# First group's experts ahead of the shared units, and later projections moved up into the first batch's maxima

**Trace summary.** How to read it: one execution, slowest core, us unless ns; L and a number is a source line. 1 busy time by engine, 2 the same in 40 slices (tenths; PEclk the granted TensorE clock), 3 DMA queues, 4 the chain that set the end, 5 groups by cost and what they waited for, 6 DMA issues and landing times.

```text
span 237.5 us, 4492 instructions
## 1 busy us (share of the span) xinstructions
PE 211.6 (89%) x1538; PEld 120.8 (51%) x1538; DVE 159.9 (67%) x354; ACT 135.9 (57%) x278; POOL 98.7 (42%) x187
## 2 busy tenths in 40 slices
PE   7997999889899989999899999986788999999970
PEld 7754754354445555546454555653434555555530
DVE  6689686479579899989993223663594365565644
ACT  2996266678777878777778874221524333434330
POOL 8888950244247669573956084042000002020203
PEclk9998559999979999999999999999999999999996
DMA  5471770243134100018000630000000260731011
GB/s 164 133 203 44 187 287 10 59 105 97 46 88 107 49 6 4 8 30 330 6 3 7 217 142 0 3 0 4 0 0 3 91 266 0 265 132 44 3 34 55
DMA packets 10422, 19.19 MB, mean 81 GB/s; under 512 B 1952, under 2 KB 7008, under 8 KB 9760
## 3 DMA queue, kind: packets, MB, share of 16 engines
q1 hardware_dynamic: 8976, 17.06, 22.4%
q10 hardware_dynamic: 1040, 1.05, 1.3%
q0 software_dynamic: 384, 0.79, 1.2%
HBM read 12.80 MB, written 1.11 MB: 59 GB/s over the span
## 4 chain that ended last, share of the span: by engine, by line
PE 64%; DVE 17%; ACT 9%; issue 5%; POOL 2%; ACTq 1%; POOLq 0%; DVEq 0%
PE ring L819 14%; PE pv_bank L845 11%; PE max_bank L981 8%; DVE top L656 4%; ACT probs_mem L554 4%; PE max_bank L828 3%; PE sum_bank L981 3%; PE ring L799 3%; PE ring L801 3%; PE ring L800 3%; DVE hid L769 2%; PE pv_bank L853 2%; DVE stats L780 2%; PE sum_bank L900 2%; PE misc_bank L900 1%
## 5 line engine op out<-in xcount | busy, mean ns | idle before, releaser
L656 DVE TENSOR_REDUCE top<-max_bank 128x2 f32<-128x512 f32 x128 | 80.9, 681 | 12.8 <-PE max_bank L828 12.7
L554 ACT ACTIVATE probs_mem<-ring 128x512 f32<-128x512 f32 x128 | 70.2, 597 | 20.3 <-PE ring L819 18.7
L819 PE MATMUL ring<-qstack,kstack 32*128 32x256 f32 x256 | 46.0, 338 | 6.4 <-ACT probs_mem L554 4.2
L828 PE MATMUL max_bank<-kstack,qstack 32*128 32x256 f32 x256 | 45.7, 349 | 1.2 <-DVE top L656 0.9
L819 PEld LDWEIGHTS ring<-qstack,kstack 32*128 32x128 f32 x256 | 29.5, 192 | 26.5 <-ACT probs_mem L554 14.5
L845 PE MATMUL pv_bank<-probs_mem,v 128*18 128x256 f32 x512 | 41.4, 396 | 0.4 <-ACT probs_mem L554 0.4
L629 ACT ACTIVATE xt<-ring 128x512 f32<-128x512 f32 x32 | 19.1, 597 | 35.2 <-PE ring L801 35.2
L769 DVE TENSOR_TENSOR hid<-xt,gates_mem 128x512 f32<-128x512 f32 x32 | 21.9, 689 | 22.3 <-ACT xt L629 22.2
L981 PE MATMUL max_bank<-hid,wf 128*128 128x512 f32 x60 | 31.8, 612 | 2.1 <-DVE hid L769 1.5
L828 PEld LDWEIGHTS max_bank<-kstack,qstack 32*128 32x128 f32 x256 | 29.1, 198 | 6.0 <-DVE top L656 1.9
L799 PE MATMUL ring<-yt_hi,wf_lo 128*128 128x512 f32 x40 | 30.7, 767 | 0.0
(11 more groups left out here) (211 smaller groups left out, 320.8 us busy)
## 6 DMA issues: line engine op xcount, KB each, us to landing
gates_mem<-gate_scratch SPq DMA_DIRECT2D x4, 2048.0 KB, 7.7
kstack<-gates_mem SPq DMA_DIRECT2D x36, 64.0 KB, 2.1
qstack<-gates_mem SPq DMA_DIRECT2D x24, 64.0 KB, 2.1
wf<-w_ffn_dram SPq DMA_DIRECT2D x1, 1408.0 KB, 7.4
xs<-x_dram SPq DMA_DIRECT2D x4, 256.0 KB, 5.6
xt<-x_t_dram SPq DMA_DIRECT2D x3, 256.0 KB, 4.3
qstack<-gates_mem POOLq DMA_DIRECT2D x12, 64.0 KB, 2.6
out_dram<-xs SPq DMA_DIRECT2D x3, 256.0 KB, 2.3
```

The costliest lines, as they stand in the source:

```text
L554: nc.scalar.activation(probs[:, i % 2, s_heads(s)[r], :], ring_of(("scores", 2 * s + r))[:, :], ACT.Exp, scale=SCALE).then_inc(probs_made, 1)
L656: dve.tensor_reduce(top[:, m_heads(m)[r], t, :], max_bank[(2 * m + r) % NMAX][:, :].rearrange("p (h k) -> p h k", h=2), AX.X, ALU.max).the ...
L819: ins = mm(ring_of(("scores", 2 * s + r))[:, kt * S:(kt + 1) * S], kstack[rows, t, k:k + P], qstack[rows, t, b * S:(b + 1) * S], start=Tru ...
L828: ins = mm(max_bank[(2 * m + r) % NMAX][:, qt * S:(qt + 1) * S], qstack[rows, t, q:q + P], kstack[rows, t, b * S:(b + 1) * S], start=True, ...
```

**Timings so far.**

| what | value |
|---|---|
| time, median of 3 runs | 244.71 us (243.72 to 245.84) |
| the profiled execution's own time | 239.34 us |
| its span | 237.5 us |
| TensorE busy | 211.6 us (89%) |
| VectorE busy | 159.9 us (67%) |
| ScalarE busy | 135.9 us (57%) |
| GpSimd busy | 98.7 us (42%) |
| granted clock 15 to 20, 20 to 25, 25 to 35, 35 to 40 us | 1.00, 0.66, 0.50, 0.97 |
| TensorE busy 15 to 20, 20 to 25, 25 to 30, 30 to 35 us | 4.12, 4.05, 4.64, 5.00 of 5.00 us each |
| TensorE busy 35 to 40, 40 to 50 us | 4.49 of 5.00, 8.27 of 10.00 us |
| VectorE busy 80 to 120 us | 37.21 of 40.00 us |
| TensorE busy 184 to 225 us | 39.93 of 41.00 us |

**Reference program.**

```python
Q, K, V = (proj(Wq, bq), proj(Wk, bk), proj(Wv, bv))
attn = softmax(Q @ K^T / sqrt(8))
x = layernorm(x + (attn @ V) @ Wo + bo)

shared_out = silu(xf @ sw1) * (xf @ sw3) @ sw2
s = sigmoid(xf @ router_w.T)
_, topk_idx = top_k(s + router_bias, 2)
gates = s_sel / (s_sel.sum() + 1e-9)
h = gelu(einsum('nd,edh->neh', xf, ew1))          # every expert, every token
y = einsum('neh,ehd->ned', h, ew2)
x = layernorm(x + shared_out + einsum('ned,ne->nd', y, comb))
```

**Change tried.**

- The unit numbering is turned: units 0 to 7 are the experts of group 0, units 8 to 15 the shared units of all groups, units 16 to 39 the experts of groups 1 to 3. The extra empty slot behind unit 5 is gone.
- Batch 7's norm, transposes and router are put 1 to 4 slots later behind the start of the units (norm at slot 2, y at 5, yT at 10, router at 11, before 1, 3, 6 and 7). Batch 6's router moves from slot 1 to slot 8 of the units.
- The last group's routing uses the GpSimd steps that the others use, over slots 12 to 22 of the units; the gates of groups 2 and 3 are loaded at slots 12 and 26.
- In attention, v of group 1 moves from score slot 3 into the first batch's maxima (list slot 8), k of group 2 from score slot 6 to list slot 11, q of group 2 from score slot 8 to list slot 13 (score slot 0 is list slot 14), v of group 2 from score slot 11 to 4, and group 3's k, q, v from 16 to 21 to 8 to 13. v of groups 1 and 0 get banks of their own (ring 1 and the V bank).
- The banks of the small products in the first 14 unit slots are three instead of two.

```diff
--- before.py
+++ after.py
@@ -36,6 +36,8 @@
 PIECES = 16
 NSH = 2
 NSHARED = NG * NSH
+
+SHARED = range(NE, NE + NSHARED)
 NUNITS = NG * (NSH + NE)
 NHB = 4
 VW = HD + 1
@@ -69,8 +71,8 @@
         slots[n + 2].m = n
     for n, job in ((0, ("first", 0)), (0, ("first", 1)), (0, ("high", 0)), (1, ("first", 2)),
                    (2, ("first", 3)), (2, ("first", 4)), (3, ("first", 5)), (4, ("first", 6)), (5, ("first", 7)), (7, ("k", 1)),
-                   (8, ("store", (1, 1))), (9, ("q", 1)), (9, ("store", (1, 0))), (10, ("shift", 0)), (12, ("v", 0)),
-                   (12, ("split rw", 0))):
+                   (8, ("v", 1)), (8, ("store", (1, 1))), (9, ("q", 1)), (9, ("store", (1, 0))), (10, ("shift", 0)),
+                   (10, ("v", 0)), (11, ("k", 2)), (12, ("split rw", 0)), (13, ("q", 2))):
         slots[n].jobs.append(job)
     at, m = {}, 12
     for s in range(NHALF):
@@ -88,50 +90,44 @@
     def put(s, *jobs):
         at[s].jobs += jobs
 
-    put(0, ("load w", 0))
+    put(0, ("store", (2, 1)), ("store", (2, 0)), ("load w", 0))
     put(1, ("bo", 0))
-    put(2, ("add bo", 0))
-    put(3, ("v", 1))
-    put(4, ("add bo", 1))
-    for s, unit in ((6, 2), (16, 3)):
-        put(s, ("k", unit))
-        put(s + 1, ("store", (unit, 1)))
-        put(s + 2, ("q", unit))
-        put(s + 4, ("store", (unit, 0)))
-        put(s + 5, ("v", unit))
-        put(s + 6, ("add bo", unit))
+    for n in range(NG):
+        put(2 + 2 * n, ("add bo", n))
+    put(4, ("v", 2))
+    for n, job in ((8, ("k", 3)), (9, ("store", (3, 1))), (10, ("q", 3)), (12, ("store", (3, 0))), (13, ("v", 3))):
+        put(n, job)
     for n in range(PIECES):
         put(18 + 2 * n, ("split w", n))
     for b in range(1, NB):
         slot = next(n for n in range(len(slots)) if slots[n].m == 8 * b + 7) + 1
         slots[slot].jobs.insert(0, ("shift", b))
+    route = (("route0", 1), ("sig", 2), ("route1", 3), ("route2", 4), ("route3", 6), ("rank", 8), ("route4", 9), ("den", 10),
+             ("route5", 11))
     for b in range(NB - 1):
         first = 8 * (b + 1)
-        for kind, n in (("norm", 2), ("attT", 3), ("wo", 4), ("y", 5), ("yT", 8), ("router", 9)):
+        for kind, n in (("norm", 2), ("attT", 3), ("wo", 4), ("y", 5), ("yT", 8)):
             put(first + n, (kind, b))
+        if b < NB - 2:
+            put(first + 9, ("router", b))
         if b % 2:
-            g = b // 2
-            for kind, n in (("route0", 10), ("sig", 11), ("route1", 12), ("route2", 13), ("route3", 15), ("rank", 17),
-                            ("route4", 18), ("den", 19), ("route5", 20)):
-                put(first + n, (kind, g))
-            put(first + 22, ("combT", b - 1))
-            put(first + 23, ("combT", b))
-            if g < 2:
-                put(first + 25, ("load gates", g))
-
-    unit_at = [NHALF + u + (u >= 6) for u in range(NUNITS)]
-    for u, s in enumerate(unit_at):
-        put(s, ("unit", u))
-        put(s + 2, ("down", u))
-    for kind, n in (("norm", 1), ("attT", 2), ("wo", 3), ("y", 3), ("yT", 6), ("router", 7), ("route a", 8), ("route b", 9),
-                    ("route c", 10)):
-        put(NHALF + n, (kind, NB // 2 - 1 if kind.startswith("route ") else NB - 1))
-    put(NHALF + 12, ("combT", NB - 2))
-    put(NHALF + 13, ("combT", NB - 1))
+            for kind, n in route:
+                put(first + 9 + n, (kind, b // 2))
+            if b // 2 < 2:
+                put(first + 22, ("combT", b - 1))
+                put(first + 23, ("combT", b))
+                put(first + 25, ("load gates", b // 2))
+    for u in range(NUNITS):
+        put(NHALF + u, ("unit", u))
+        put(NHALF + u + 2, ("down", u))
+    for n, job in ((2, ("norm", NB - 1)), (4, ("attT", NB - 1)), (5, ("wo", NB - 1)), (5, ("y", NB - 1)), (8, ("router", NB - 2)),
+                   (9, ("combT", 4)), (10, ("yT", NB - 1)), (10, ("combT", 5)), (11, ("router", NB - 1)), (12, ("load gates", 2)),
+                   (24, ("combT", NB - 2)), (25, ("combT", NB - 1)), (26, ("load gates", 3))):
+        put(NHALF + n, job)
+    for kind, n in route:
+        put(NHALF + 11 + n, (kind, NG - 1))
     for g in range(NG):
-        s = unit_at[NSHARED + NE * g + NE - 1]
-        if g < 2:
-            put(s + 2, ("load gates", g + 2))
+        s = NHALF + last_of(g)
         for f, (group, _, _) in enumerate(FIN):
             if group == g:
                 put(s + 3, ("accT", f))
@@ -144,7 +140,18 @@
 
 
 def group_of(u):
-    return divmod(u, NSH) if u < NSHARED else ((u - NSHARED) // NE, NSH + (u - NSHARED) % NE)
+    if u in SHARED:
+        return divmod(u - SHARED.start, NSH)
+    e = u if u < NE else u - NSHARED
+    return e // NE, NSH + e % NE
+
+
+def first_of(g):
+    return min(u for u in range(NUNITS) if group_of(u)[0] == g)
+
+
+def last_of(g):
+    return max(u for u in range(NUNITS) if group_of(u)[0] == g)
 
 
 
@@ -281,16 +288,23 @@
 
 
         uses, bank_of, before = [], {}, {}
-        latest = {}
+        latest, rotation = {}, 0
+
+        early_bank = {("v", 1): (ring[1], 6), ("v", 0): (pv_bank, 7)}
         for n, slot in enumerate(slots):
-            banks = [misc_bank, sum_bank] if n < tail else [misc_bank] + max_bank[1:] if n < tail + 3 else [misc_bank, pv_bank]
+            banks = ([misc_bank, sum_bank] if n < tail else [misc_bank, max_bank[2]] if n < tail + 3
+                     else [misc_bank, pv_bank, max_bank[2]] if n < tail + 14 else [misc_bank, pv_bank])
             for kind, u in slot.jobs:
-                use = ("third", u) if kind == "unit" and u < NSHARED else (kind, u)
+                use = ("third", u) if kind == "unit" and u in SHARED else (kind, u)
                 if use[0] not in TAKER:
                     continue
-                bank = banks[len(uses) % len(banks)]
+                uses.append(use)
+                if use in early_bank:
+                    bank_of[use] = early_bank[use][0]
+                    continue
+                bank = banks[rotation % len(banks)]
+                rotation += 1
                 before[use], bank_of[use], latest[bank.name] = latest.get(bank.name), bank, use
-                uses.append(use)
         made = {u: sum(w[0] != "third" for w in uses[:i + 1]) for i, u in enumerate(uses)}
         taken = {u: sum(taker(w) == taker(u) for w in uses[:i + 1]) for i, u in enumerate(uses)}
         staged = [u for u in uses if u[0] in ("q", "k")]
@@ -328,7 +342,9 @@
 
         def wait_bank(eng, u):
 
-            if before[u] is not None:
+            if u in early_bank:
+                eng.wait_ge(first_read, early_bank[u][1])
+            elif before[u] is not None:
                 wait_taken(eng, before[u])
             elif bank_of[u] in max_bank:
                 eng.wait_ge(max_taken, 2 * NHALF)
@@ -399,7 +415,7 @@
                             for u in range(1, NG):
                                 wait_stored(sp, u)
                         else:
-                            wait_hid(sp, NSHARED + NE * (n - 1) - 1)
+                            wait_hid(sp, NE - 1 if n == 2 else last_of(1))
                         for i in range(2):
                             sp.wait_ge(gate_stored[i], 16 * (n + 1))
                         src = gate_dram.rearrange("(o g) e t -> o g (e t)", o=1)[:, n, :]
@@ -623,14 +639,14 @@
                         if b >= 2:
                             wait_hid(act, b - 2)
                         bank = ring_of((kind, b))
-                        if b < NSHARED:
+                        if b in SHARED:
                             nc.scalar.activation(act_out[:, b % 2, :], bank[:, :], ACT.Tanh, scale=0.5).then_inc(act_made, 1)
                         else:
                             nc.scalar.activation(act_out[:, b % 2, :], bank[:, :], ACT.Gelu).then_inc(act_made, 1)
                     if kind == "accT":
                         g, t0, t1 = FIN[b]
                         if t0 == 0:
-                            act.wait_ge(down_made, NSHARED + NE * (g + 1))
+                            act.wait_ge(down_made, last_of(g) + 1)
                             if g:
                                 act.wait_ge(misc_made, made["finT", g - 1])
                         c = slice(t0 * P, t1 * P)
@@ -716,41 +732,6 @@
                         chain(dve.tensor_reduce(den[:, :], picked[:, :, :], AX.X, ALU.add))
                         chain(dve.tensor_scalar(den_inv[:, :], den[:, :], 1e-9, None, ALU.add))
                         dve.reciprocal(den_inv[:, :], den_inv[:, :]).then_inc(route_dve, 1)
-                    if kind == "route a":
...
                     if kind == "unit":
                         g, n = group_of(b)
                         dve.wait_ge(act_made, b + 1)
@@ -760,7 +741,7 @@
 
                             dve.scalar_tensor_tensor(out=act_out[:, b % 2, :], in0=act_out[:, b % 2, :], scalar=1.0,
```

(24 more changed lines are left out.)

**Estimate beforehand.** TensorE was taken to set the end in both changed stretches, with total work unchanged, so only its idle time and clock could give. Sum: 244.7 - 3.5 + 0.5 - 0.5 = 241.2, rounded to 241.5 us, range 238.3 to 245.0 us.

**Effect.** The kernel now needs 4.0% less time.

The changed kernel takes 232.25 us (median of 6, 230.98 to 233.61) against 244.42 us (median of 6, 240.35 to 246.08) for the kernel before, measured together: a ratio of 0.960 (95% interval 0.950 to 0.970). A second measurement of the same two kernels gave 231.38 against 245.91 us, ratio 0.944 (0.934 to 0.954). The ratios compare only executions close to each kernel's fastest, and the medians take all of them. The ten of the changed kernel took 230.3 to 233.6 us, all at 0.965 to 0.974.

The account below looks back on a forecast made before the run.

Parts of the forecast that it names:

- The first units: 158 to 178 us: TensorE is idle 5.15 of 20.00 us, of which about 3.5 us were expected back.
- The largest gap, 2.7 us: In the first units: transpose of group 2's gates waits behind GpSimd, which first did batch 7's normalisation; change puts routing ahead.
- The last group's routing off VectorE: First units: routing chain, part of 5.52 of 6.00 us of VectorE, goes to idle GpSimd; within the 3.5 us.
- Table loads of ScalarE: Units: ScalarE changes between gelu and tanh or exp twice more, mostly hidden behind two ring banks; 0.5 us cost.
- The first batch: 15 to 30 us: v of group 1 and k, q of group 2 fill TensorE gaps where clock falls; 0.5 us gained.
- The strongest way to the other side: Low clock lasts with its work, about 2 us before first scores; last group's gates some 3 us late: 246.5 us.

**Why the prediction was wrong.**

The prediction was 241.5 us (238.3 to 245.0; its sum gave 241.2); measured were 232.25 us. The direction was right, and the forecast size was about a third or less of the measured one: 3.2 us forecast, 12.2 us measured between the medians, 9.4 and 9.9 us between the fastest executions of the two measurements.

The main cause of the outcome is two things that add up, and each was measured with the other left out. The new end alone (the order of the units, batch 7 later, the last group's routing on GpSimd, the banks), with the projections at their old places, took 237.3 us against 245.6 us; TensorE's idle time behind the last exponential fell from 14.5 to 10.0 us (10.7 us in the changed kernel). The moved projections alone took 239.3 us against 245.6 us with only 0.8 us less idle time in the profile, so their gain is TensorE's granted clock: a mean of 0.954 to 0.962 in three of four executions, and 0.913 in the fourth. With both, it was 0.965 to 0.974 in all ten executions, where the kernel before had 0.894 to 0.948 in 45 (0.955 in its profile). In the kernel before, a microsecond more at half clock lengthened the span by 0.42 us. By that price, which is rough, the fastest executions of the two, 12.5 us apart in time at half clock, owe the clock 5.3 of their 10.0 us of span.

- *The first units: 3.5 of 5.15 us of idle time back.* The mechanism was right, the size somewhat too small in idle time and much too small in time. The prediction counted the gaps of 158 to 178 us only, where the units began at 143.5 us, and took two thirds of them. In the same window the changed kernel has 1.06 us of idle time for 5.15 us, and 3.9 us less from the last exponential to the end. The timed gain of the new end alone was 6 to 7 us at like clocks and 8.3 us between the medians; a cost of the clock behind the gaps had no term.
- *The largest gap, 2.7 us, is the gates' transpose behind GpSimd.* Right, and it is gone. With that step alone moved in the kernel before, the time at like clocks fell by about 1.5 us; a new wait of 1.0 us for VectorE took up part of the gap. The gap cost more than its length: in four of the five profiles that have it, the clock fell to half for 3.4 us at its end.
- *The last group's routing off VectorE.* Named, but priced as part of the 3.5 us. With this routing put back on VectorE the changed kernel took 237.4 us, 5 to 6 us more: a wait of 3.4 us of TensorE came, inside which the clock fell to half and stayed there for 6.8 us, idle time was 1.9 us more in all, and the mean clock was 0.948 or 0.949 in each execution. What the order of the units, batch 7's later slots and the banks give each was not measured apart.
- *Table loads of ScalarE: 0.5 us.* Two more came, as forecast. The one at unit 0 was not hidden: it put about 1.3 us on the chain and made TensorE wait 1.0 us, at a point where no earlier unit's down product was there to fill the time (this reason is read from the slot list, not tested). The one at 158.1 us cost nothing, as TensorE was fully busy around it.
- *The first batch: 0.5 us, since moved work at half clock only pushes other work along.* This is the step that failed. It took the low stretch as fixed in place and length, and had no term for what the move would do to the clock; measured alone the move was worth 6.3 us between the medians. With the moved projections it began at 29.4 us and lasted 10.2 us, where it had been 21.6 to 35.3 us, and the second one at 66 us did not come. So v of group 1 and k, q of group 2, 3.25 us of matmuls, were done at full clock ahead of the first exponential, which came only 1.0 us later, and the attention part behind it became 4.3 us shorter. The last exponential ended at 140.2 to 140.6 us in all four profiles of kernels with these projections moved and at 143.5 to 150.7 us in the seven without.
- *The prediction took the time before as a fixed number.* The median of 244.7 us stood over a profile at 239.3 us, and the prediction subtracted idle time of the profile from the median. The gap of 5 us between them was a sign of executions with more time at half clock, for which the sum had no term: the kernel before took 240.2 us at a mean clock of 0.948 and 251.5 to 252.2 us at 0.895.
- *The strongest way to the other side*, low clock as long as the work in it and late gates for the last group, did not come: with the moved work ahead of it the first low stretch was 10.2 us long, where it had been 13.7 us, and in the changed kernel no wait of TensorE for the last group's gates stood out (the longest in 195 to 222 us was 0.4 us).

What stays open is why the moved projections raise the clock. A gap of TensorE often stood ahead of a fall: before 21.6 us and 66.0 us in the kernel before, inside the 3.4 us wait with the routing back on VectorE, at the end of the gates' wait with only the projections moved. But filled gaps among the first maxima did not bring the gain: with v of groups 1 and 0 alone moved into them the median clock was 0.942 against 0.934 and the ratio 1.001 (0.992 to 1.010). With two unread products put there the median clock was 0.947 against 0.914, yet the time was undecided (ratio 1.013, 0.995 to 1.031; the two products are added work), and the first low stretch, from 31 us, lasted 17 us. With group 3 alone moved the gap at 62.8 us and the low stretch behind it went, yet the median clock was 0.934; with group 3 alone put back in the changed kernel the clock was 0.912 to 0.924 in three of four executions. Only kernels with all the projections moved had clocks above 0.95 in most executions, and of these not the one with the last group's routing on VectorE (0.948 or 0.949). The k and q of group 2 alone were not tried.

**What to carry to other kernels.**

Where the median of the timed runs lies well above the profiled run's own time, read the granted clock before making the sum: here a microsecond at half clock cost about 0.4 us, and by that estimate half of a 10 us gain was that. A stretch in which a late chain (norm, transposes, routing) and the work that follows it share an engine can gain from putting units first that need nothing of the chain, and the chain on an engine that has little else to do; here the two together took 3.9 to 4.5 us of idle time out of the units. An idle gap costs more than its length if the clock falls with it, as it did at a 2.7 us gap in four of five profiles. But filling the short gaps of one stretch did not pay here, so price the whole pattern by experiment, and from more than one profile.

**What the runs showed of the hardware that was not expected.**

The granted clock fell to half for 3.4 to 20.5 us at a time, at places that differ from one execution to the next of one kernel: the changed kernel's first profile has one low stretch (29.4 to 39.6 us), its second also one of 3.4 us from 139.3 us. It also stayed at half while TensorE was fully occupied, in the changed kernel with group 3's projections put back (11.00 of 11.00 us busy at a clock of 0.53 in 86 to 97 us). The Trainium skill, "TensorE: Matmul & The Clock Gate", section "Part 1: The HAM clock gate", has the clock halved by default and after idleness and released by activity. The traces agree in part: low stretches followed or began in gaps in several kernels, as at the 2.7 us gap in four of five profiles. They do not agree for the stretch just named, with 18.07 of 19.00 us busy ahead of it and TensorE busy throughout; there the measurement decides.

The mean clocks of separate executions of the kernel before come mostly in a few repeated values (0.948, 0.940, 0.934, 0.927, 0.901, 0.895), and the times mostly follow them: 240.2 to 240.5 us at 0.948, 250.3 to 250.5 us at 0.901 and 251.5 to 252.2 us at 0.895.
